# When the step inputs of the next scan direction are made, and when TensorE fills its second row

**Profiler page.** How to read it: one execution, slowest core, us unless ns; L and a number is a source line. 1 busy time by engine, 2 the same in 40 slices (tenths; PEclk the granted TensorE clock), 3 DMA queues, 4 the chain that set the end, 5 groups by cost and what they waited for, 6 DMA issues and landing times.

```text
span 4256.9 us, 27160 instructions
## 1 busy us (share of the span) xinstructions
PE 3463.3 (81%) x9240; PEld 1609.8 (38%) x9240; DVE 3223.3 (76%) x2098; ACT 2017.0 (47%) x2105; POOL 3023.7 (71%) x1422
## 2 busy tenths in 40 slices
PE   5666666477999999487999997688999995899999
PEld 2222222135434333154344342363333332644443
DVE  5999899889888888989898889898898994100000
ACT  2434344354665657455756565455656553211111
POOL 3888788789888889798988898798899893000000
PEclk8777778779999999688999998798999997999999
DMA  2111111111222223112332232112232330012222
GB/s 80 56 45 45 44 45 65 51 35 58 100 98 99 95 99 103 60 36 73 106 110 87 99 113 81 45 62 80 95 106 94 100 101 34 23 52 74 75 77 70
DMA packets 79409, 316.23 MB, mean 74 GB/s; under 512 B 9244, under 2 KB 16284, under 8 KB 79272
## 3 DMA queue, kind: packets, MB, share of 16 engines
q1 hardware_dynamic: 79272, 314.51, 21.8%
HBM read 306.55 MB, written 7.93 MB: 74 GB/s over the span
## 4 chain that ended last, share of the span: by engine, by line
PE 34%; DVE 30%; ACT 17%; issue 9%; POOL 8%; DMA 0%; SPq 0%; DVEq 0%; POOLq 0%; ACTq 0%
DVE h L1021 18%; PE ps L1525 12%; PE ps L1546 9%; ACT ps L655 6%; DVE dbu L1006 6%; POOL h L514 5%; POOL acc L535 3%; ACT L655 3%; PE ps L1257 3%; ACT hid L796 2%; PE ps L1389 2%; ACT L796 2%; PE ps L1421 2%; PE ps L1442 1%; ACT dt L645 1%
## 5 line engine op out<-in xcount | busy, mean ns | idle before, releaser
L1021 DVE TENSOR_TENSOR_SCAN h<-ps,dbu 128x1024 f32<-128x1024 f32 x768 | 1756.1, 2287 | 203.6 <-ACT ps L655 149.4
L514 POOL TENSOR_TENSOR h<-h,cbc 128x1024 f32<-128x1024 f32 (+1 forms) x768 | 1519.5, 1984 | 432.6 <-DVE h L1021 430.9
L655 ACT ACTIVATE ps<-dt,ch 128x1024 f32<-128x1024 f32 x768 | 858.8, 1118 | 1418.0 <-DVE h L1021 1416.1
L535 POOL TENSOR_TENSOR acc<-acc,h 128x1024 f32<-128x1024 f32 x602 | 1428.5, 2386 | 92.6 <-DVE h L1033 60.4
L1546 PE MATMUL ps<-hid,ring 128*128 128x512 f32 x2304 | 1071.6, 605 | 2.2 <-DVE x L1164 2.2
L1525 PE MATMUL ps<-xln,ring 128*128 128x512 f32 x2304 | 1048.0, 599 | 27.1 <-ACT dt L645 19.6
L1006 DVE TENSOR_TENSOR dbu<-dtu,ps 128x1536 f32<-128x1536 f32 (+2 forms) x576 | 897.3, 1558 | 95.7 <-PE ps L1354 94.3
L1525 PEld LDWEIGHTS ps<-xln,ring 128*128 128x128 f32 x2304 | 440.0, 192 | 551.3 <-issue 515.4
L1546 PEld LDWEIGHTS ps<-hid,ring 128*128 128x128 f32 x2304 | 444.3, 194 | 527.6 <-issue 490.4
L796 ACT ACTIVATE hid<-ps,b_sb 128x512 f32<-128x512 f32 x384 | 253.9, 685 | 442.5 <-PE ps L1525 440.6
L1354 PE MATMUL ps<-bcs,sel 128*128 128x512 bf16 (+2 forms) x576 | 223.1, 387 | 289.0 <-DVE dbu L1006 179.5
(11 more groups left out here) (136 smaller groups left out, 2140.2 us busy)
## 6 DMA issues: line engine op xcount, KB each, us to landing
ring<-in_wpk SPq DMA_DIRECT2D x192, 768.0 KB, 4.2
cbc<-c_rows SPq DMA_DIRECT2D x256, 512.0 KB, 3.7
spare<-in_x SPq DMA_DIRECT2D x7, 1536.0 KB, 8.1
out<-x SPq DMA_DIRECT2D x4, 1536.0 KB, 6.7
ring<-qk_rows SPq DMA_DIRECT2D x4, 576.0 KB, 6.0
ring<-in_wqkv SPq DMA_DIRECT2D x4, 576.0 KB, 7.0
tmp<-in_gmat SPq DMA_DIRECT2D x4, 448.0 KB, 3.4
u<-in_x SPq DMA_DIRECT2D x1, 1536.0 KB, 9.0
```

Source lines behind the costliest of these rows:

```text
L514: pool.tensor_tensor(h[:, j, first:], h[:, j, first:], cbc[:, n % 2, first:], ALU.mult).then_inc(hc_done, 1)
L535: pool.tensor_tensor(acc[:, j, :], so_far[:, j, :], h[:, j, :], ALU.add).then_inc(acc_done, count)
L655: act.activation(banks(DA, 2), dt[:, k % 2, j, :], ACT.Exp, scale=nega[:, j, n + k * N:n + k * N + 1]).then_inc(da_done, 1)
L1021: dve.tensor_tensor_scan(rev(h[:, j, :], k), rev(banks(DA, 2), k), rev(dbu[:, n % 2, j, :], k), 0.0, ALU.mult, ALU.add).then_inc(scan_done, 1)
```

**Starting point.**

| What | Value |
| --- | --- |
| time, median of 3 runs | 4258.57 us (4257.79 to 4259.75) |
| the profiled execution | 4258.86 us, span 4256.9 us |
| TensorE matmul busy | 3463.3 us (81%) |
| VectorE busy | 3223.3 us (76%) |
| GpSimd busy | 3023.7 us (71%) |
| ScalarE busy | 2017.0 us (47%) |
| chain that ended last | PE 34%, DVE 30%, ACT 17%, issue 9%, POOL 8% |

**Task.**

```python
def _selective_scan(u, dt, A, Bs, Cs):
    def step(h, inp):
        dtt, ut, bt, ct = inp
        dA = jnp.exp(dtt[..., None] * A)
        h = h * dA + (dtt * ut)[..., None] * bt[:, :, None, :]
        y = jnp.einsum('bkdn,bkn->bkd', h, ct)
        return (h, y)
    ...
...
h = jax.nn.gelu(jnp.einsum('bsd,edh->ebsh', x, w1) + b1[:, None, None, :], approximate=False)
y = jnp.einsum('ebsh,ehd->ebsd', h, w2) + b2[:, None, None, :]
out = jnp.einsum('bse,ebsd->bsd', masked, y)
```

**Change tried.** The last state's slot held the three step inputs of the next direction. In images 1 to 3 they are now made in the slots of states 12, 13 and 14. So that they don't overwrite what the running direction still reads, `dtu` and `tmp` become two buffers `work` that change roles with each direction: one holds the step input (and, before it, the rest of the rows' split), the other is scratch. The start of the next image's sum, three ScalarE copies in states 12 to 14 of the last direction, moves as a whole to state 15, as its buffer is free only then. TensorE, in the last slot of a direction, fills the second half of the next direction's first row after one expert piece, no longer after all those of the third part.

```diff
-        dtu = sb("dtu", [P, CT, L])
+        work = [sb(f"work_{i}", [P, CT, L]) for i in range(2)]
-        tmp = sb("tmp", [P, CT, L])
...
+        def step_buf(k):
+            return work[k % 2]
+        def scratch(k):
+            return work[1 - k % 2]
+        def rest_of(k):
+            return step_buf(k)[:, CT - 1, :]
...
             def start_sum(b, j):
                 act.wait_ge(u_ready, b * CT + (j + 1))
-                act.activation(tmp[:, j, :], u[:, j, :], ACT.Copy, scale=dsum[:, j:j + 1]).then_inc(acc_init, 1)
+                act.wait_ge(*emptied(("b", b - 1, K - 1, N - 1, len(columns(b - 1)) - 1)))
+                act.activation(scratch(0)[:, j, :], u[:, j, :], ACT.Copy, scale=dsum[:, j:j + 1]).then_inc(acc_init, 1)
...
-                if k == K - 1 and n - (DT_N + CT + 1) in range(CT) and after:
-                    start_sum(b + 1, n - (DT_N + CT + 1))
+                if k == K - 1 and n == N - 1 and after:
+                    for j in range(CT):
+                        start_sum(b + 1, j)
...
             def step_input(b, k, j):
                 dve.wait_ge(dt_read, dt_use(b * K + k, j, NH - 1) + 1)
                 if k == 0 and b:
                     dve.wait_ge(u_ready, b * CT + (j + 1))
-                dve.tensor_tensor(dtu[:, j, :], dt[:, k % 2, j, :], u[:, j, :], ALU.mult).then_inc(dtu_done, 1)
+                if k == TURN:
+                    dve.wait_ge(u_turn, b * (2 * CT) + 2 * CT)
+                if k == GN_K + 1 and b + 1 < NB:
+                    dve.wait_ge(*emptied(("sums", b + 1, 1)))
+                if j == CT - 1:
+                    dve.wait_ge(split_step, (b * K + k + 1) * SPLIT_STEPS)
+                dve.tensor_tensor(step_buf(k)[:, j, :], dt[:, k % 2, j, :], u[:, j, :], ALU.mult).then_inc(dtu_done, 1)
...
                 scan(b, k, n, 0)
...
-                if after and last:
+                if after and last and not b:
                     step_input(*after, 0)
...
                 scan(b, k, n, 1)
-                if after and last:
+                if after and last and not b:
                     step_input(*after, 1)
...
+                if after and b and n - INPUT_N in range(CT):
+                    step_input(*after, n - INPUT_N)
                 outputs(b, k, n)
                 scan(b, k, n, 2)
                 if not last:
                     inputs(b, k, n + 1, 2 if first else 1)
                 elif after:
-                    step_input(*after, 2)
+                    if not b:
+                        step_input(*after, 2)
                     for s in range(len(columns(after[0]))):
                         inputs(*after, 0, s)
...
-                third(b - 1, m, 2)
+                if n == N - 1 and after:
+                    if m < SIDE:
+                        side(b - 1, m, 2)
+                    expert_pieces(b - 1, m, 2, slice(0, 1))
+                    b_half(*after, 0, 1)
+                    expert_pieces(b - 1, m, 2, slice(1, None))
+                else:
+                    third(b - 1, m, 2)
                 if k == 0:
                     steps_read(b, k, n)
-                if n == N - 1 and after:
-                    b_half(*after, 0, 1)
```

More of the change, by code:

```diff
@@ L107, in build @@
         BLOCKS = [(j, o) for j in range(CT) for o in range(CT) if abs(j - o) <= 1]
-        gm_w = tmp[:, 0, 0:len(BLOCKS) * P].rearrange("p (g n) -> p g n", n=P)
-        rest = tmp[:, 2, :]
+        gm_w = work[1][:, 0, 0:len(BLOCKS) * P].rearrange("p (g n) -> p g n", n=P)
         vv = spare[:].rearrange("p t l -> p (t l)").rearrange("p (s c) -> p s c", c=C)
@@ L205, in build @@
         SUM_PE = 2
-        ROW_N, DT_N, SUM_N, FOLD_N = 6, 8, 4, 2
+        ROW_N, DT_N, SUM_N, FOLD_N, INPUT_N = 6, 8, 4, 2, 12
         GN_K = 2
@@ L524, in total @@
                 if k == 0 and n == 0 and b:
-                    pool.tensor_tensor(tmp[:, j, :], tmp[:, j, :], h[:, j, :], ALU.add).then_inc(acc_done, count)
+                    pool.tensor_tensor(scratch(k)[:, j, :], scratch(k)[:, j, :], h[:, j, :], ALU.add).then_inc(acc_done, count)
                     return
@@ L529, in total @@
                 if k == TURN and n == 0:
-                    pool.tensor_tensor(tmp[:, j, :].rearrange("p (w h) -> p w h", h=HH), turned_rows(acc[:, j, :]),
+                    pool.tensor_tensor(scratch(k)[:, j, :].rearrange("p (w h) -> p w h", h=HH), turned_rows(acc[:, j, :]),
                                        h[:, j, :].rearrange("p (w h) -> p w h", h=HH), ALU.add).then_inc(acc_done, count)
                     return
-                so_far = tmp if n == 1 and (k == TURN or k == 0 and b) else acc
+                so_far = scratch(k) if n == 1 and (k == TURN or k == 0 and b) else acc
                 pool.tensor_tensor(acc[:, j, :], so_far[:, j, :], h[:, j, :], ALU.add).then_inc(acc_done, count)
@@ L634, in split_middle @@
                     act.wait_ge(*emptied(("rows", b, k, NH - 1)))
-                act.activation(bcs[MID:, k % 2, :], rest[MID:, :], ACT.Copy).then_inc(split_step, 1)
+                act.activation(bcs[MID:, k % 2, :], rest_of(k)[MID:, :], ACT.Copy).then_inc(split_step, 1)
             def split_last(b, k):
                 act.wait_ge(split_step, (b * K + k) * SPLIT_STEPS + 4)
-                act.activation(bcs[LOW:, k % 2, :], rest[LOW:, :], ACT.Copy).then_inc(split_step, 1)
+                act.activation(bcs[LOW:, k % 2, :], rest_of(k)[LOW:, :], ACT.Copy).then_inc(split_step, 1)
             def step_sizes(b, k, j, s, bank, count=1):
@@ L668, in turn_image @@
                 if i < CT:
-                    act.activation(tmp[:, j, :].rearrange("p (w h) -> p w h", h=HH), turned_rows(u[:, j, :]),
+                    act.activation(scratch(TURN - 1)[:, j, :].rearrange("p (w h) -> p w h", h=HH), turned_rows(u[:, j, :]),
                                    ACT.Copy).then_inc(u_turn, 1)
@@ L672, in turn_image @@
                     act.wait_ge(u_turn, t0 + (j + 1))
-                    act.activation(u[:, j, :], tmp[:, j, :], ACT.Copy).then_inc(u_turn, 1)
+                    act.activation(u[:, j, :], scratch(TURN - 1)[:, j, :], ACT.Copy).then_inc(u_turn, 1)
             def first_window(b, k, n):
@@ L819, in side @@
                         for s in range(NH):
-                            norm_squares(b, 0, tmp, s)
+                            norm_squares(b, 0, scratch(0), s)
                     if T_KV <= m < T_TILE:
@@ L978, in split_half @@
                 use = "rows", b, k, s
-                dve.tensor_tensor(rest[:, part], banks(bank_of(use)), bcs[:, k % 2, part], ALU.subtract
+                dve.tensor_tensor(rest_of(k)[:, part], banks(bank_of(use)), bcs[:, k % 2, part], ALU.subtract
                                   ).then_inc(emptied(use)[0], 1)
@@ L984, in split_first @@
                 dve.wait_ge(split_step, (b * K + k) * SPLIT_STEPS + 1)
-                dve.tensor_tensor(rest[:], xd[:], bcs[:, k % 2, :], ALU.subtract).then_inc(split_step, 1)
+                dve.tensor_tensor(rest_of(k), xd[:], bcs[:, k % 2, :], ALU.subtract).then_inc(split_step, 1)
             def split_rest(b, k):
                 dve.wait_ge(split_step, (b * K + k) * SPLIT_STEPS + 3)
-                dve.tensor_tensor(rest[LOW:, :], rest[LOW:, :], bcs[LOW:, k % 2, :], ALU.subtract).then_inc(split_step, 1)
+                dve.tensor_tensor(rest_of(k)[LOW:, :], rest_of(k)[LOW:, :], bcs[LOW:, k % 2, :], ALU.subtract).then_inc(split_step, 1)
             def step_input(b, k, j):
@@ L1005, in inputs @@
                 dve.wait_ge(*filled(("b", b, k, n, s)))
-                dve.tensor_tensor(dbu[:, n % 2, :, a:z], dtu[:, :, a:z], tiles(banks(RB)[:, 0:z - a], z - a), ALU.mult
+                dve.tensor_tensor(dbu[:, n % 2, :, a:z], step_buf(k)[:, :, a:z], tiles(banks(RB)[:, 0:z - a], z - a), ALU.mult
                                   ).then_inc(row_free, 1)
@@ L1478, in side @@
                     if m == T_NORM:
-                        norm_var(b * 3 + 1, tmp, 0)
+                        norm_var(b * 3 + 1, scratch(0), 0)
                     if 1 <= i + 1 < TT:
@@ L1504, in side @@
                     if m == T_NORM:
-                        norm_var(b * 3 + 1, tmp, 1)
+                        norm_var(b * 3 + 1, scratch(0), 1)
                     if m == T_TILE - 1:
@@ L1563, in second_layer, with expert_pieces @@
                 expert_second(b * E_B + ec, p, o)
-            def expert_pieces(b, m, part):
+            def expert_pieces(b, m, part, chosen=slice(None)):
                 at = steps_at(b + 1, m)
-                for c in pieces(m, part) if m >= T_PAIR else ():
+                for c in pieces(m, part)[chosen] if m >= T_PAIR else ():
                     q, r = c // PIECES, c % PIECES
```

**Predicted.** No engine alone bounds images 1 to 3; savings come only where all three stand still, at turns. Savings of 16 and 6 us, minus 4 us for copies, make 18 us less: 4240 us, range 4218 to 4260 us.

**Outcome.** Run time stayed within half a per cent, down by 0.14%.

| What | Before | After |
| --- | --- | --- |
| time, median of 22 runs each | 4258.94 us | 4252.32 us |
| lowest and highest | 4257.03 to 4260.58 us | 4250.51 to 4257.44 us |
| span of the profiled execution | 4256.9 us | 4249.0 us |

The ratio is 0.9986, with a 95% interval of 0.998 to 0.9992: the kernel is 6.6 us faster, 0.16% by the medians. The forecast was 18 us.

What follows compares the result with a forecast made beforehand.

Steps and rivals of the forecast that it cites:

- The wait for the second half goes: At six turns amid the expert stretch, most of VectorE's 4.39 us wait for the row's second half goes: 16 us saved.
- the pieces put behind the fill fit in while VectorE multiplies and scans: In a direction's last slot, expert pieces moved behind TensorE's second fill still run, but fit beside VectorE's work; no cost counted.
- The inputs give back in their new slots nearly what they free: Step inputs moved to states 12 to 14, where VectorE is full, cost there nearly what they free at the turn.
- 6 us of gain for the five turns without expert pieces: The other five turns gain only by the last step input's shorter path, about 1.2 us each: 6 us.
- The three ScalarE copies cost 1.3 us at each of three image changes, 4 us: At three image changes, the copies, now in one slot ahead of the last decay, cost about 1.3 us each: 4 us.
- The way to the other side: Step inputs lengthen states 12 to 14, costing over 11 turns some 20 us more than the fill saves: 4262 us.

**Why the prediction was right in direction and wrong in size.**

The forecast was 18 us less; it came to 6.6 us less (4258.94 to 4252.32 us, ratio 0.9986, interval 0.998 to 0.9992).

**Main cause.** The change ends VectorE's wait for the second half of the row of B, but pays for it by moving the step inputs (the products `dtt * ut` of the next direction) from the last state's slot to the slots of states 12 to 14, where they cost most of their time. Against before, those slots grew by 32.6 us in sum, and the last slots shrank by 44.3 us. With the 33 step inputs cut to one column the changed kernel took 4224.7 us, so at their new place they cost 27.6 us. With the same cut the kernel before took 4260.06 us against 4259.13 us, so at the old place they cost nothing that can be measured: at the six turns with expert pieces their time turned into waits for TensorE, and of the 10.2 us that the last slots did gain, states 12 to 14 gave back 7.1 us, with a slower clock. With the fill late and only the inputs moved the kernel was 14.2 us slower than before (4273.32 us); adding the early fill took 21.0 us off, which leaves about the 6.6 us measured.

**The wait for the second half goes.** Right. At the turn to direction 3 it fell from 4.4 to 0.5 us. The prediction counted 16 us over six turns, as four turns at 3.5 us and two at 1 us; with the fill alone the last slots of the directions were 14.8 us shorter in sum, 3.9 us at each of the three turns to direction 3 and 0.8 to 2.0 us at each of the three to direction 2. What it said next, that the pieces put behind the fill fit in while VectorE multiplies and scans, failed for the fill alone: TensorE stood idle 3.1 us before its second fill, since the third step input still lay ahead of the product that frees the bank, and VectorE then waited 1.6 us for the next state's row. Of the 14.8 us only 3.5 us were left in the time (4255.65 us), and the interval just includes no change. With the third input alone out of the way that idle time was 0.9 us, and the kernel took 4248.91 us.

**The inputs give back in their new slots nearly what they free.** This is the step that failed. The words said about even; the sum had no term for the longer slots, and even counted 6 us of gain for the five turns without expert pieces. Measured with the inputs moved and the fill left late, states 12 to 14 grew by 32.7 us over 11 turns, while the last slots gained 22.4 us.

At the five turns without pieces the step held: the last slots gained 20.5 us, states 12 to 14 grew by 15.5 us, and the 5.0 us between them are near the 6 us counted. At the turn to direction 1 the last slot gained 5.6 us each time. A part of it is the clock: TensorE had waited 4.05 us behind a step input there and then ran at the lower clock, six matmuls in 4.40 us; with the inputs moved it waited 2.19 us and took 2.84 us for them.

It failed at the six turns with pieces: the last slots gained 1.9 us and states 12 to 14 grew by 17.2 us. There the time of the step input was hidden behind TensorE. At the turn to direction 3 of image 3, TensorE's first fill began at 3333.64 us, half a microsecond before VectorE was done with the input. With the input gone VectorE waited 5.3 us for that fill (3.8 us in images 1 and 2). At the turn to direction 2 its wait for the second half grew from 1.49 to 4.40 us. In the new slots nothing hides the input: a scan to scan distance of 3.53 us became 4.45 us around a 1.20 us step input.

**The three ScalarE copies cost 1.3 us at each of three image changes, 4 us.** Too high. In the trace of the change the three copies take 3.21 us, a decay follows them, and the scan behind that waits 0.53 us. That is 0.5 us at each change and 1.6 us in all at most, not 4.

**The way to the other side** (that the kernel gets slower, to 4262 us) named the mechanism that ate the gain. It said that each step input lengthens a full slot by about 1.2 us, while the turn gives back only half; measured it is about 1.0 us (32.6 us for 33), and the turns gave back two thirds (22.4 us). It set the loss above the fill's gain, though. Its 4262 us follow only if the 20 us are the loss before the fill's 16 us are taken off, and not a loss beyond them, as its words have it. With the inputs out of the way the fill was worth 21.0 us.

A moved step input also holds up GpSimd. In the trace, GpSimd's two half products beside a moved step input take 3.49 us, without it 2.60 us. The Trainium skill, page GPSIMD Engine Reference, section Specifications, states that these two engines share their SBUF interfaces and contend when a VectorE instruction has two SBUF inputs, as the step input has; the trace agrees, with those two durations. How much of the 27.6 us is this and how much is VectorE's own path was not separated. The old place had more of it: there the 33 step inputs took 57.1 us in sum, in the new slots 47.9 us.

What stays open: states 0 to 11 gave back 4.5 us after the change. The lower clock falls in other places from kernel to kernel, but no run held it fixed, so its share isn't known. Nor was a kernel built that moves the first two inputs only at the turns without pieces, where moving paid.

**What to carry to other kernels.**

Before an instruction is moved off a turn, look at what its engine would wait for next if it weren't there: if another engine's fill arrives as the instruction ends, its time is already free, and any full slot that takes it in will charge for it. When three engines are each over 92% busy, price a move by what leaves the path at the old place and what enters it at the new one, and leave the instruction's own length out of the first number. Do it for each kind of turn: here the move freed 20.5 us at five turns and 1.9 us at six. And what an order on one engine is worth can depend on where another engine's work lies (here 3.5 us or 21 us), so two such parts want four measurements, not two.

**What the runs showed of the hardware.**

TensorE's clock made small idle times dearer than they look. With the fill alone moved, TensorE stood idle 3.12 us; before it the granted clock was 1.00 of 2.4 GHz, right behind it, from 1275.9 to 1279.3 us, 0.59, mostly the 1.2 GHz level, and four matmuls took 3.07 us in place of 1.88. With only the third input moved the idle time was 0.93 us and the same four took 1.88 us. The Trainium skill, page TensorE: Matmul & The Clock Gate, section HAM oscillation — how this bites in real kernels, describes the same for a kernel whose TensorE waits for DMAs: the work behind the wait starts at the lower clock. The trace agrees, with 3.07 against 1.88 us.

The same is seen at the turn to direction 1: behind an idle time of 4.05 us (before) six matmuls took 4.40 us and the clock was 0.50, behind 2.19 us (after) they took 2.84 us and it was 1.00.

The lower clock also appeared where no instruction of that slot had changed. With the step inputs at the old place cut to one column, state 14 before the turn to direction 2 ran for 5 us at a clock of 0.50 where it had been 1.00, and took 2.4 us more. In both kernels TensorE had been busy 2.78 of the 5.00 us ahead, so that share alone doesn't decide it. Most slot lengths repeated from image to image to 0.1 us, which let effects of a microsecond be read from one trace; but some in image 3 differed by up to 2.4 us, such as the last slot before direction 3, 18.6 us after the change against 17.1 in images 1 and 2.

A step input took 1.19 us at the least and up to 2.7 us at the old place beside GpSimd's work; median 1.39 us before and 1.22 us after. The extra time is a wait for GpSimd's running instruction to end. Cut to one column, a step input still took 1.59 us, and ended 0.02 us after GpSimd's product (turn to direction 1, image 1):

```profile
1031.23 2.34 POOL L514 TENSOR_TENSOR h<-h,cbc 128x1024 f32<-128x1024 f32 x1
...
1032.00 1.59 DVE L998 TENSOR_TENSOR dtu<-dt,u 128x1 f32<-128x1 f32 x1
```

All 29 one-column step inputs that took over 0.3 us, in the two kernels with that cut, ended within 0.02 us of the end of a GpSimd instruction. At full width the same one took 2.68 us, 1.08 us from the end of the product to its own. Scans, which read one input from SBUF and one from PSUM, took 2.24 to 2.29 us in both kernels, whatever GpSimd did.
